# Three row scatters of a decoder's routing stage, moved between other GpSimd operations

## What was changed

In GpSimd's step of the second stage, scatters 1, 2 and 3 of a tile stood together at the head. Scatter 1 stays there; scatter 2 now stands after the power, scatter 3 after the second weight subtraction. Scatter 0 stays at the end of the step before. Nothing else differs.

```diff
                 for i in range(NB + 9):
                     scatter(i - 9, 1)
-                    scatter(i - 9, 2)
-                    scatter(i - 9, 3)
                     we_low(i - 4, 0)
                     pow_(i - 6)
+                    scatter(i - 9, 2)
                     c_low(i - 3)
                     we_low(i - 6, 1)
+                    scatter(i - 9, 3)
                     xhl_low(i - 6)
                     x1_low(i)
                     ao_low(i - 5)
                     scatter(i - 8, 0)
```

## The computation

```python
x = _layernorm(x + attn(x))                     # stage 1
q, k, v = x @ Wq.T, ctx @ Wk.T, ctx @ Wv.T      # stage 2, 16 heads of 16
x = _layernorm(x + softmax(q k^T / 4) v @ Wo.T)
scores = sigmoid(x @ router_weight.T)           # stage 2, 32 experts
group_scores = top_k(scores + bias, by 4 groups, 2).sum(-1)
topk_idx = top_k(where(best 2 groups, scores + bias, 0), 4)
w = 2.5 * scores[topk_idx] / sum                # stage 3 from here
x = _layernorm(x + sum_k w_k * expert_k(x) + shared(x))
```

## Where the time went without the edit

| | |
|---|---|
| median of 3 executions | 855.97 us (849.55 to 856.87) |
| profiled execution, its own time | 855.33 us |
| profiled execution, span in the trace | 853.4 us |
| GpSimd busy | 526.2 us (62%) |
| VectorE busy | 591.1 us (69%) |
| ScalarE busy | 518.5 us (61%) |
| TensorE busy | 647.7 us (76%) |
| busy from 340 to 540 us of the span, in stage 2 | VectorE 169.2, TensorE 148.2, ScalarE 130.6, GpSimd 120.3 of 200 us |
| mean granted TensorE clock | 0.855 |
| first to last scatter in stage 2 | 339.8 to 569.0 us, 64 of them, median 960 ns |

### Its profile

How to read it: one execution, slowest core, us unless ns; L and a number is a source line. 1 busy time by engine, 2 the same in 40 slices (tenths; PEclk the granted TensorE clock), 3 DMA queues, 4 the chain that set the end, 5 groups by cost and what they waited for, 6 DMA issues and landing times. The chain is left out here.

```text
span 853.4 us, 24503 instructions
## 1 busy us (share of the span) xinstructions
PE 647.7 (76%) x7778; PEld 530.0 (62%) x7778; DVE 591.1 (69%) x2170; ACT 518.5 (61%) x1494; POOL 526.2 (62%) x641
## 2 busy tenths in 40 slices
PE   3799999999994787877886677308989898989300
PEld 2588888888883665656665555206777777766200
DVE  5798888888873579888887889734435445445395
ACT  5699989988882898676766665202255554545100
POOL 5778999989986354656566556640035555545574
PEclk9899999999998898677668775557999999999755
DMA  9100000000000223343333432418424444541283
GB/s 320 48 13 2 3 2 14 19 3 2 3 3 21 75 80 94 112 120 119 118 106 107 137 120 93 134 71 187 113 59 140 132 123 132 145 131 46 91 276 127
DMA packets 57131, 77.69 MB, mean 91 GB/s; under 512 B 8488, under 2 KB 46512, under 8 KB 56880
## 3 DMA queue, kind: packets, MB, share of 16 engines
q1 hardware_dynamic: 46208, 56.37, 23.1%
q0 software_dynamic: 7680, 16.87, 5.6%
q10 hardware_dynamic: 3120, 2.88, 1.0%
HBM read 44.39 MB, written 27.49 MB: 84 GB/s over the span
## 5 line engine op out<-in xcount | busy, mean ns | idle before, releaser
L1762 POOL DMA_INDIRECT y_rows<-yo,xg x96 | 94.6, 986 | 131.9 <-DVE yo L1888 104.0
L1809 ACT ACTIVATE gT<-bank 128x512 f16<-128x512 f16 x96 | 57.2, 597 | 89.6 <-PE bank L1977 64.5
L1926 PE MATMUL bank<-gT,we_hi 128*128 128x128 f16 x768 | 89.6, 229 | 15.7 <-ACT gT L1809 10.2
L1877 DVE TENSOR_TENSOR eh_lo<-eh,eh_hi 128x128 f16<-128x128 f32 x96 | 28.1, 293 | 86.1 <-ACT eh_hi L1799 60.6
L1251 ACT ACTIVATE scx<-bank,mnx 128x128 f32<-128x128 f32 x256 | 74.1, 420 | 14.4 <-DVE mnx L1325 14.4
L1926 PEld LDWEIGHTS bank<-gT,we_hi 128*128 x768 | 54.0, 101 | 43.4 <-issue 28.4
L503 ACT ACTIVATE sc<-sc,mn 128x128 f32<-128x128 f32 x256 | 79.7, 396 | 0.0
L1184 POOL DMA_INDIRECT x_rows<-rows,slot_ix x64 | 63.5, 991 | 21.4 <-issue 18.1
L677 DVE CUSTOM_DVE_ANT_0 sc<-bank,rel 128x128 f32<-128x128 f32 x256 | 57.8, 286 | 10.4 <-PE bank L786 10.4
L1156 POOL TENSOR_TENSOR we_lo<-east,we_hi 128x768 f16<-128x768 f32 x32 | 52.6, 1644 | 11.9 <-ACT we_hi L1225 11.7
L1556 PE MATMUL bank<-ident,scx 128*128 128x128 f32 x256 | 54.7, 355 | 3.3 <-ACT scx L1251 3.2
(11 more groups left out here) (291 smaller groups left out, 2482.6 us busy)
## 6 DMA issues: line engine op xcount, KB each, us to landing
xg<-x_rows SPq DMA_DIRECT2D x96, 129.0 KB
east<-in_experts SPq DMA_DIRECT2D x32, 384.0 KB
rows<-xhl SPq DMA_DIRECT2D x16, 512.0 KB
yg<-y_rows SPq DMA_DIRECT2D x16, 512.0 KB, 4.7
x_rows<-padrow SPq DMA_DIRECT2D x33, 129.0 KB, 4.0
wst<-in_wcat SPq DMA_DIRECT2D x8, 256.0 KB, 5.9
cst<-in_ctx_t SPq DMA_DIRECT2D x16, 128.0 KB, 3.4
out<-fin ACTq DMA_DIRECT2D x16, 128.0 KB, 3.0
```

What stands on the lines that cost most here:

```text
L1762: pool.indirect_dma_start(c.y_rows, bass.IndirectOffsetOnAxis(ap=xg_word(U32, n % G, 0), axis=0), yo[:, n % YO], None, bounds_check=NDEST ...
L1809: act.activation(gT[:, n % U], GT_BANK[n % 2], ACT.Copy).then_inc(gt_r, 1)
L1926: done = pe.matmul(o[:, m * width:(m + 1) * width], lhs(x_, k, m), rhs(y_, k, m), start=t == 0, stop=t == 5)
```

## Expected

VectorE was taken to set the second stage's step, not GpSimd. Shorter holds of the product and group sum made about 0.6 us a step, over 11 steps 7 us: 849 us, range 838 to 861.

## On the chip

Change in run time: +0.49%.

The changed kernel takes 858.49 us (median of 37 runs, 853.9 to 864.09), the kernel before 854.79 us beside it (37 runs). The ratio is 1.0049, with a 95% interval of 1.0034 to 1.0064: slower by half a per cent, 4 us.

The account below looks back on a forecast made before the run.

Parts of the forecast that it names:

- the group sum meets the short feature subtraction instead of the long one: VectorE's 128x4 addition in stage 2, held until GpSimd's operation is over, would take 0.3 to 0.6 us less a step.
- The idle 1.86 us ahead of the slots: VectorE's one long idle stretch in a stage 2 step, beside 84.6% busy from 340 to 540 us.
- the product ahead of the slots: VectorE's 0.47 us product in stage 2: the first weight subtraction would be done before it, 0.28 us less.
- The strongest way to the other side: Group sum held through the feature subtraction and the long one behind it, 2.1 us instead of 0.85, 11 times: 868 us.
- The later context and xhl subtractions, counted as nothing: On GpSimd they come 1.26 and 1.2 us later; their TensorE readers had about that much room, so no cost.

## Looking back

### Why the prediction was wrong

The prediction was 849 us, faster by 7 us; measured were 858.49 us against 854.79 us, slower by 4 us. The time lies within the stated range (838 to 861 us) and in the likeliest class, within 1%, but the direction was wrong, and so was the mechanism on which the sum rested; that the range held it is no merit of the sum.

**The main cause.** The change puts a scatter between GpSimd's power and its context subtraction, and so the group sum on VectorE arrives ahead of the end of both the context subtraction and the long weight subtraction behind it, instead of only during the latter. It waits for both: 2.44 us instead of 1.11 us in the steady steps, 29.5 instead of 13.4 us over the 16 tiles, on the engine whose chain sets the step. This is shown and not only argued: with the group sum made by a reduction that reads one SBUF operand, which took 0.16 us in every step, the changed order went from half a per cent slower than the kernel before to 1.6% faster (ratio 0.9842), and beat the old order with the same reduction (856.72 us) by 11.6 us.

**Point by point.**

- *The step that failed:* "the group sum meets the short feature subtraction instead of the long one (0.3 to 0.6 us less)"; the feature subtraction is that of the context. It met the short one, and was then held through the long one too. Two rows with ends 0.02 us apart had shown that it waits until GpSimd's operation is over; that it gets its turn between these two, which stand back to back, was assumed, and no row of them showed it. The runs show that it does not, and not with a scatter between them either: with scatter 2 between the two subtractions the sum still took 2.46 us.
- *The idle 1.86 us ahead of the slots* was read as the slack of a bounding engine. It was a cost of its own: with four scatters in a row TensorE's signals for the counts and the logits came up to 2.6 us after the matmuls, 0.9 us after the last scatter. The change breaks the run, the signals come at once, and the idle time is gone. That is worth as much in a steady step as the longer holds cost, and without it the change would have lost more. Breaking the run alone, with nothing changed from the power on, gave 1.0% by the ratio (0.9899; medians 848.33 and 860.06 us).
- *The other holds:* the product ahead of the slots fell from 0.47 to 0.18 us, as forecast. The raw weights were overlooked: the first weight subtraction, 2.5 us earlier, now meets them, 0.88 us instead of 0.18.
- *The sum for a steady step:* group sum +1.33, raw weights +0.70, product -0.29, idle time -1.86, which makes -0.12; the step went from 17.44 to 17.53 us. Most of the missing 0.2 us is a new wait of VectorE's statistics for TensorE, 0.22 us.
- *Where the 4 us are:* not in the steady steps. In the profiled executions the changed kernel reaches the slots of the fourth tile 1.7 us earlier, and from there to those of the eleventh both kernels take about 122 us. From the eleventh to the last it is 59.3 us before and 63.8 us after: the first weight subtractions run out there, the late signals no longer cost as much, and the group sum is still held for three more tiles, 1.3 us longer each. With the one-operand reduction the same stretch took 59.0 us in the changed order and 57.3 us in the old one, so the group sum's hold accounts for the larger part of this loss of 4.4 us, and 1.7 us between the orders remain without it.
- *The strongest way to the other side* named the mechanism that came (held through both, 2.1 us instead of 0.85) with 868 us. The mechanism was right, and its price nearly so: 1.25 us a step was forecast and 1.33 us measured. (The 0.85 us was that of one step; nine of the sixteen sums took 1.11 us before.) The time was too high by 10 us, because the gain from the signals was missing on both sides of the forecast.
- *The later context and xhl subtractions, counted as nothing:* right for the steady steps. Putting the context subtraction back ahead of scatter 2 and leaving the rest as changed gave the same time (ratio 1.0035 against 1.0049). The xhl subtraction starts 1.08 us after the normalized tile's operation, against 1.07 us before, and waits 0.2 us for ScalarE: it is later in the step only because the group sum's hold makes the normalized tile late. It is what comes next, though: with the group sum made by the reduction, xhl starts 3.26 us after that operation, and TensorE waits for it 11 times, 19.6 us in all. In the last step it shows in the changed kernel too. There xhl starts 3.8 us after the normalized tile's operation on VectorE (551.1), against 1.2 us before (549.6):

```profile
552.06 1.65 POOL L1156 TENSOR_TENSOR we_lo<-east,we_hi 128x768 f16<-128x768 f32 x1
553.88 0.98 POOL L1184 DMA_INDIRECT x_rows<-rows,slot_ix  x1 [0.17 <-issue]
554.88 0.69 POOL L1175 TENSOR_TENSOR xhl<-xs,xhl 128x256 f16<-128x256 f32 x1
```

These are GpSimd's rows of the changed kernel: weight subtraction, scatter, then xhl. How much of the 4 us this lateness makes by itself was not measured; it may be part of the 1.7 us above.

### What to carry to other kernels

When a tiny operation takes several times what it should and its end matches another engine's, look at what that engine has next in line, not only at what it is doing: a reorder that puts two of its operations behind the arrival can cost both. Whether it does has to be read from rows, as not every operation next in line went ahead here. Count every operation of the bounding engine that can be held so, or give it a form that reads one SBUF operand; here that alone took the new order from 1.0049 to 0.9842 of the time before. And an idle stretch of the bounding engine is slack only once its releaser is known and on time: two engines that start at the same instant, long after the record that should have released them, point to something else.

### What the runs showed of the hardware

- *The hold.* VectorE's operations with two operands in SBUF (`tensor_tensor`, `scalar_tensor_tensor`) waited for GpSimd's subtractions, to 0.02 to 0.06 us after the end of a context or weight subtraction (group sum, raw weights, product); operations of the same stretch with one operand in PSUM, and the reduction with one operand in SBUF (0.16 us), did not. The Trainium skill, "SBUF — State Buffer", section "Who interferes with whom", says that a VectorE instruction with two SBUF inputs contends with a GpSimd instruction that reads SBUF; its section "SBUF: two separate sides" adds that whichever starts first has the shared ports for its whole instruction. The trace agrees with the first part. For the order it shows more than this: a context or weight subtraction directly behind the running GpSimd operation went ahead of the waiting VectorE operation, behind a subtraction (2.19 us) as behind a scatter (2.14 us), while a scatter that is followed by another scatter held nothing (0.18 us).
- *The limits of this order.* It depends on when VectorE's operation starts. Of 59 that started during a scatter with a context or weight subtraction directly behind it (stage 2 of all eight kernels), the 57 that started 0.33 us or more after the scatter's start were held, and the two that started 0.31 us after it took 0.18 us. The first group sum of each kernel that has the addition started 0.08 us before the end of the context subtraction and took 0.17 us, with the weight subtraction directly behind. And it depends on what stands next: an operation that started during the xhl subtraction went ahead of that of x1 directly behind it (0.56 us instead of 0.28, up to 0.15 us after the end of xhl). What sets the difference is open.
- *Late signals.* With four indirect scatters in a row (0.96 us each, 0.30 us apart) TensorE's signals to ScalarE and VectorE came 1.3 to 2.6 us late in most steps of the kernel before (up to 3.3 us in that with the reduction) and about 0.9 us after the last scatter's end; with three in a row up to 1.2 us late, and 0.9 to 1.0 us after the last one's end; with two, 0.01 us late, also where they were due 0.8 us after the second one's end. Breaking the run was worth 1.0%. That the run causes it is shown by that; by what path a run of scatters keeps back another engine's signals is open, and whether it is the number in a row or the time that they take was not tried.
